# Turnings of the probabilities at the end of a step, scores of four heads before scores of eight

### What does this kernel compute?

```python
h = layernorm(emb + (graph @ emb) @ dense_w + dense_b)          # emb: token + segment + position
# attention on layernorm(h): scores inside a band of 32 to each side, 0 elsewhere in the row of 128
band = [sum(Q * roll(K, -d)) where 0 <= pos + d < N else 0  for d in -32..32]
attn = softmax(pad(band, N))
h = h + (attn @ V) @ Wo + bo
# experts on layernorm(h): top 2 of 8 by router logits, softmax over the two
h = h + sum(weight_k * (gelu(x @ Wi[e_k] + bi[e_k]) @ Wo_ffn[e_k] + bo[e_k]))
```

### Which lines change?

In an even step TensorE now makes the third q/k product and the router's product before the output product, and all three turnings of the probabilities come last. In an odd step the output product comes after the third q/k product and after the turning of `x`; the first turning follows it, and the second and third follow the value product. The scores of a sequence are made in a first group of four heads and a second of eight (before: eight, then four). Ring order, ScalarE's evictions, and VectorE's `residual2` and `low` are moved to match.

```diff
--- before.py
+++ after.py
@@ -21,7 +21,7 @@
 NP = B // 2
 SLOT = HALF + S
 PITCH = NH * SLOT
-HEAD_PAIRS = ((0, 4), (4, 6))
+HEAD_PAIRS = ((0, 2), (2, 6))
 NE, F = 8, 768
 FC = F // P
 T = B * S
@@ -52,9 +52,9 @@
         q = [("qk", p + 1, 3 * odd + i) for i in range(3)]
         u = [("turn", t, i) for i in range(3)] if t >= 0 else [None] * 3
         if odd:
-            row = [q[0], ("v", s - 1, 1), q[1], ("v", s, 0), u[0], q[2], u[1], ("v", s, 1), u[2]]
+            row = [q[0], ("v", s - 1, 1), q[1], ("v", s, 0), q[2], u[0], ("v", s, 1), u[1], u[2]]
         else:
-            row = [q[0], q[1], ("v", s, 0), u[0], q[2], u[1], u[2]]
+            row = [q[0], q[1], ("v", s, 0), q[2], u[0], u[1], u[2]]
         order += [x for x in row if x]
     order += [("v", B - 2, 0), ("v", B - 2, 1), ("v", B - 1, 0)]
     order += [("turn", B - 3, i) for i in range(3)] + [("v", B - 1, 1)]
@@ -719,9 +719,9 @@
                         x2_t(q)
                     if s >= 1:
                         fill(s - 1)
-                        turned(s - 1, 0)
                     qk(p + 1, 2)
                     if s >= 1:
+                        turned(s - 1, 0)
                         turned(s - 1, 2)
                     if a + 1 < NP:
                         segment(2 * a + 2)
@@ -1016,13 +1016,13 @@
                     if s >= 1:
                         normalise(s - 1)
                     values(s, 0)
-                    if t >= 0:
-                        residual2(t)
                     if a < NP:
                         norm0(a)
                         stat1(a)
                     if q >= 0:
                         take_logits(q)
+                    if t >= 0:
+                        residual2(t)
                     if s >= 1:
                         turned(s - 1, 1)
                 else:
@@ -1033,11 +1033,11 @@
                     if a < NP:
                         x_parts(a)
                     values(s, 0)
+                    if a < NP:
+                        low(a)
                     if t >= 0:
                         residual2(t)
                     turned(s - 1, 1)
-                    if a < NP:
-                        low(a)
                     if s in PLACE_AT:
                         place(PLACE_AT[s], False, True)
                     if s in CHOOSE_AT:
@@ -1280,16 +1280,14 @@
                     if q >= 0:
                         turn_x2(q, min(a + 1, NP), len([s_ for s_ in PLACE_AT if s_ < s]))
                     values(s, 0)
+                    qk(p + 1, 2)
+                    if q >= 0:
+                        router(q)
                     if t >= 0:
                         output(t)
                     if s >= 1:
-                        turn_prob(s - 1, 0)
-                    qk(p + 1, 2)
-                    if q >= 0:
-                        router(q)
-                    if s >= 1:
-                        turn_prob(s - 1, 1)
-                        turn_prob(s - 1, 2)
+                        for u in range(3):
+                            turn_prob(s - 1, u)
                 else:
                     qk(p + 1, 3)
                     if s in PLACE_AT:
@@ -1297,16 +1295,16 @@
                     values(s - 1, 1)
                     qk(p + 1, 4)
                     values(s, 0)
-                    if t >= 0:
-                        output(t)
-                    turn_prob(s - 1, 0)
                     qk(p + 1, 5)
-                    turn_prob(s - 1, 1)
                     if a < NP:
                         if s in PLACE_AT:
                             pe.wait_ge(rank_free, PLACE_AT[s] + 1)
                         turn_x(a, max(q + 1, 0))
+                    if t >= 0:
+                        output(t)
+                    turn_prob(s - 1, 0)
                     values(s, 1)
+                    turn_prob(s - 1, 1)
                     turn_prob(s - 1, 2)
             scores(B - 2, 0)
             for u in range(3):
```

### What does the profiler show before the change?

How to read it: one execution, slowest core, us unless ns; L and a number is a source line. 1 busy time by engine, 2 the same in 40 slices (tenths; PEclk the granted TensorE clock), 3 DMA queues, 4 the chain that set the end, 5 groups by cost and what they waited for, 6 DMA issues and landing times.

```text
span 901.9 us, 19640 instructions
## 1 busy us (share of the span) xinstructions
PE 785.8 (87%) x6264; PEld 734.1 (81%) x6264; DVE 545.9 (61%) x1435; ACT 442.4 (49%) x873; POOL 469.3 (52%) x466
## 2 busy tenths in 40 slices
PE   2378999999999999999899961499999999999995
PEld 1377888988898889888898851399999999999994
DVE  3644657565867576666765576655555555555553
ACT  3125555665555555655555533344444444444441
POOL 4454442545265546575534456446655566566543
PEclk9989999999999999999999976699999999999998
DMA  9134445554555566557545788488533333333210
GB/s 201 44 85 132 127 120 158 150 143 114 150 167 117 124 150 166 128 114 141 147 119 128 161 186 172 144 211 222 82 55 54 56 51 53 53 54 55 36 16 1
DMA packets 167099, 103.42 MB, mean 115 GB/s; under 512 B 76651, under 2 KB 154669, under 8 KB 167003
## 3 DMA queue, kind: packets, MB, share of 16 engines
q1 hardware_dynamic: 148874, 81.89, 37.0%
q0 software_dynamic: 17216, 17.92, 11.5%
q10 hardware_dynamic: 912, 2.36, 1.0%
HBM read 52.45 MB, written 51.28 MB: 115 GB/s over the span
## 4 chain that ended last, share of the span: by engine, by line
PE 72%; DVE 9%; ACT 6%; DMA 5%; issue 4%; POOL 2%; SPq 1%; POOLq 0%; DVEq 0%; ACTq 0%
PE ps_h L1596 14%; PE ps_y L1619 14%; PE ps_r L1155 11%; PE ps_hT L1608 5%; PE ps_r L1189 5%; PE ps_s L1179 4%; PE ps_r L1163 4%; PE ps_o L1204 3%; PE ps_o L1212 3%; PE ps_m L1134 3%; PE ps_m L1126 2%; DMA prob<-shear 2%; DVE prob L882 2%; DVE band_sum L872 2%; ACT prob L631 2%
## 5 line engine op out<-in xcount | busy, mean ns | idle before, releaser
L1465 POOL DMA_INDIRECT out_rows<-ffn_yw,ffn_pair x71 | 112.0, 1577 | 115.4 <-DMA out_rows<-ffn_yw,ffn_pair 68.8
L1596 PE MATMUL ps_h<-w_in_all,ffn_xT 128*128 (+1 forms) x710 | 144.1, 349 | 0.6 <-issue 0.5
L1596 PEld LDWEIGHTS ps_h<-w_in_all,ffn_xT 128*128 128x128 f32 (+1 forms) x710 | 114.4, 191 | 18.1 <-issue 1.2
L1539 DVE TENSOR_TENSOR ffn_y_part<-ps_y,ffn_out_b 128x192 f32<-128x192 f32 x71 | 25.4, 358 | 130.4 <-PE ps_y L1619 130.4
L1503 ACT ACTIVATE ffn_hT_hi<-ps_hT 128x512 fp32r<-128x512 f32 (+1 forms) x142 | 61.9, 489 | 83.0 <-PE ps_hT L1608 83.0
L1495 ACT ACTIVATE ffn_h<-ps_h 128x768 f32<-128x768 f32 x71 | 57.7, 813 | 80.2 <-PE ps_h L1596 79.1
L463 POOL TENSOR_TENSOR prob<-prob,band_max 128x780 f32<-128x780 f32 x32 | 49.5, 1546 | 89.6 <-DVE band_max L867 89.6
L1619 PE MATMUL ps_y<-w_out,ffn_hT_hi 128*128 x426 | 93.0, 354 | 0.7 <-ACT ffn_hT_hi L1503 0.7
L1453 POOL DMA_INDIRECT ffn_x<-x_rows,ffn_pair x71 | 77.3, 1088 | 28.0 <-issue 20.1
L1189 PE MATMUL ps_r<-ident,prob 128*128 128x128 f32 x384 | 57.8, 282 | 29.0 <-DVE prob L882 26.3
L1189 PEld LDWEIGHTS ps_r<-ident,prob 128*128 128x128 f32 x384 | 45.2, 147 | 38.3 <-issue 34.9
(11 more groups left out here) (179 smaller groups left out, 1651.4 us busy)
## 6 DMA issues: line engine op xcount, KB each, us to landing
shear<-score SPq DMA_DIRECT2D x32, 768.0 KB, 5.1
prob<-shear SPq DMA_DIRECT2D x32, 390.0 KB, 4.2
w_in_all<-w_up SPq DMA_DIRECT2D x8, 1152.0 KB
w_out<-in_wout SPq DMA_DIRECT2D x8, 576.0 KB, 12.6
up_raw<-in_wi SPq DMA_DIRECT2D x8, 384.0 KB
w_up<-up_hi SPq DMA_DIRECT2D x8, 384.0 KB
w_up<-up_raw SPq DMA_DIRECT2D x8, 384.0 KB
w_up<-up_hi SPq DMA_DIRECT2D x16, 192.0 KB
```

The source lines that it names most:

```text
L1465: pool.indirect_dma_start(out, bass.IndirectOffsetOnAxis(ap=token(t), axis=0), yw[t % 3][:], None, bounds_check=T - 1, oob_is_err=False, c ...
L1596: mm = pe.matmul(ps_h[t % 2][:, c0:c1], xT[k][0:n, cx, :], w_in[0:n, bass.ds(e, 1), cw, c0:c1].rearrange("p o f -> p (o f)"), start=i == 0 ...
```

### How fast was the old version?

| what | value |
|---|---|
| time, median of 3 runs | 905.93 us (900.87 to 907.22) |
| profiled execution: time / span | 903.76 us / 901.9 us |
| TensorE matmul busy, share of the span | 785.8 us (87%) |
| VectorE / ScalarE / GpSimd busy | 545.9 / 442.4 / 469.3 us |
| mean granted TensorE clock | 0.965 of full speed |
| TensorE busy from 120 to 240 us / 240 to 360 us / 360 to 480 us | 114.37 / 113.98 / 113.16 us of 120 us |

### What happened to the run time?

Slower: a run takes 1.6% more time than it did.

The changed kernel took 920.40 us (median of 4 runs, 915.53 to 921.94) against 906.49 us for the kernel before; the ratio is 1.0158, with a 95% interval of 1.0101 to 1.0215. The change made the kernel slower.

The account below looks back on a forecast made before the run. TensorE was taken to set the attention loop's pace, losing time mainly waiting for VectorE's normalising. 905.93 - 15 (even steps) + 21 (odd steps) = 912 us, with 897 to 921 us in 8 of 10 cases.

Parts of the forecast that it names:

- The even step: On TensorE, q/k product and router ahead of the output product cover the turnings' wait: 1.0 us each, 15 us gained.
- The scores: Four heads first are copied sooner, but VectorE's later residual holds the second weighing back about as much: counted as nothing.
- The odd step: TensorE stands 1.5 us for x before its turning, output product queued behind, in 14 steps: 21 us lost.
- The way to the other side: Half the odd-step stall lost, late bands holding steps anyway, and 7.0 us score waits saved: 896 us; over 1% faster 0.18.

### Why was the prediction right in its direction and short in its size?

The forecast was 912 us, within 897 to 921 us, with "within 1%" as the likeliest outcome; the kernel took 920.40 us, 1.58% slower (1.01% to 2.15%). The direction came out; the outcome given the best chance did not come, and the time lies at the upper edge of the range.

**The main cause.** In the odd steps the change put the turning of x ahead of the output product on TensorE. x is made by VectorE behind the normalising of the probabilities, so TensorE reaches the turning 1.9 us too early and stands there, with about 2 us of ready work (the output product) queued behind the wait. The 14 waits add up to 28.2 us in the trace. Making x earlier on VectorE, with TensorE's order left as changed, brought the kernel from 920.4 to 891.4 us; moving only the turning of x back behind the output product brought it to 897.2 us. Both are about 1% faster than the kernel before, measured beside them at 904.0 us (0.989 and 0.992 of it), where the changed kernel took 1.016 of the kernel before.

**The even step: right in mechanism, its price partly by luck.** The prediction said that a q/k product and the router's product, put ahead of the output product, would cover the wait for the normalised probabilities, for 1.0 us a step and 15 us in all. The usual even step fell from 15.66 to 14.62 us, and the 15 even steps by 13.1 us: the first became 1.8 us longer, the other 14 fell by 14.9 us together. The price of 1.0 us was the mean of 18 waits, 18.4 us in all; but four of these, 6.0 us together, stand in odd steps, and the 14 in even steps average 0.89 us. That the mean came so near the 1.04 us of the usual step is luck. With this part alone the kernel took 892.56 us, about 11 us less than the kernel before.

**The scores: right.** The prediction counted four heads first as nothing, because VectorE's later residual would hold the second weighing back in exchange. The waits for copied scores (7.0 us before, 1.9 us after) became waits of the weighing (4.1 us in 13), and with the old order put back the kernel took 921.3 us, its usual steps unchanged.

**The odd step: right in mechanism, too small in size.** This is the step of the prediction that missed: it priced TensorE's stand at 1.5 us in each of 14 steps, 21 us. The usual odd step became 1.91 us longer and the 15 odd steps together 29.1 us. Measured per step, the stand is 1.91 us instead of 1.5 us. Three things were left out:

- The chain to x was taken over as it stood in the trace before, from the value product's start at 313.68 us to the end of x at 317.48 us: 3.80 us. After the change it takes 326.29 - 322.20 = 4.09 us, mainly because one small operation of VectorE, L874 (the denominator of the softmax), takes 0.51 instead of 0.17 us. It runs from 323.58 to 324.09 us while GpSimd works on L452 from 323.04 to 324.07 us; before, the same operation of GpSimd had ended at 314.71 us, ahead of L874 at 315.07 us. The shift of the step laid the two over each other (rows below). In the traces of the six kernels of this case L874 runs 192 times: 40 of these took over 0.3 us, and each of the 40 ended within 0.04 us of an elementwise operation of GpSimd. The Trainium skill says, in "SBUF — State Buffer", section "Who interferes with whom", that a VectorE instruction with two SBUF inputs contends with a GpSimd instruction that reads SBUF; the trace agrees, L874 has two such inputs and ends when L452 does.
- The q/k product was taken as 1.28 us. From the end of the value product at 323.24 to its own end at 324.43 us it is 1.19 us, so TensorE arrives 0.1 us earlier still. 0.3 + 0.1 makes 1.5 into 1.9 us.
- Three odd steps lost far more than the usual 1.91 us: 4.5, 3.5 and 3.1 us. In each the granted clock of TensorE was down behind the wait (0.90 to 0.91 over the whole step, 1.00 in the same steps before). The first of them also waited 1.2 us at the second weighing. The last waited 3.8 us for x. Its band, the diagonal of the scores that a DMA reads back for the softmax, came late (VectorE stood 2.55 us for it), but that put the start of the normalising only 0.3 us later in the step than usual. The larger part is again the chain to x: from the start of the normalising it took 5.30 instead of 3.71 us, as L874, L881 and L837 took 0.77, 0.77 and 1.39 us instead of 0.51, 0.17 and 0.66 us, under operations of GpSimd.

The two operations before (first two rows) and after the change:

```profile
313.69 1.02 POOL L452 TENSOR_TENSOR h_res<-h,attn_bo 128x384 f32<-128x384 f32 x1
315.07 0.17 DVE L874 SCALAR_TENSOR_TENSOR denom<-e_zero,band_sum 128x12 f32<-128x12 f32 x1
...
323.04 1.03 POOL L452 TENSOR_TENSOR h_res<-h,attn_bo 128x384 f32<-128x384 f32 x1
323.58 0.51 DVE L874 SCALAR_TENSOR_TENSOR denom<-e_zero,band_sum 128x12 f32<-128x12 f32 x1
```

Over the loop the even steps' term was a little too high (15 us for 13.1 measured) and the odd steps' too low (21 us for 29.1 measured); both errors put the forecast below the measured time.

**The way to the other side: it came in one step.** The prediction's strongest rival was that half of the odd step's stall is given back, since steps whose band comes late are held by that transfer anyway. In the first odd step it came: the turning of the probabilities had waited 2.42 us before, the turning of x waited 2.00 us after, and the step became 0.4 us shorter. In the step with the latest band it did not: 2.09 us before, 3.81 us after, and the step became 3.1 us longer, for x stands behind the same normalising and its own making comes on top. In 11 of the other 12 steps TensorE had not waited for the probabilities at all, so nothing was there to give back.

### What carries over to other kernels?

When work is moved forward to fill a wait, look up the last input of everything that is moved, the small things too: here a turning of 0.5 us, moved ahead of ready work of 2 us, took back twice what the rest of the change had gained. An engine that works through its list in order is best given the work whose inputs are ready first; where a late input is made from values that were ready long ago, its producer can be moved instead. A small wait covered by such a move is worth only its own length, while the new one is measured against a chain on another engine, and that chain can itself be stretched when a third engine's work comes to lie over it.

### What did the runs show of the hardware that was not expected?

The same wait of about 1.9 us was mostly harmless to TensorE's clock, but not always. Granted clock of the changed kernel in five odd steps (stretch, its length, PE busy, PEclk, then DMA share and GB/s):

```profile
96.46:115.09 18.63, 15.43 (x122) 0.91 0.41 111
190.92:206.92 16.00, 13.82 (x123) 1.00 0.46 133
221.53:239.13 17.60, 15.42 (x122) 0.90 0.42 110
253.75:269.76 16.01, 14.12 (x131) 1.00 0.46 134
437.79:457.36 19.57, 15.50 (x123) 0.91 0.43 111
```

In the third of them TensorE stood 1.92 us before the turning of x, as in the second and the fourth within 0.3 us, and the work behind it ran slow:

```profile
232.81 1.12 PE L1144 MATMUL ps_m<-ident,x 128*128 128x128 f32 x4 [1.92 <-DVE x L785]
233.72 3.30 PE L1212 MATMUL ps_o<-w_o,oT 128*128 128x192 f32 x12
```

From 232.81 to 237.10 us the mean granted clock was 0.61 of full speed, so most of that stretch ran at 1.2 GHz, the lower of the clock's two levels; the output product took 3.30 instead of 2.12 us. In the other two such steps it took 3.41 and 3.53 us. The three output products alone cost 1.29 + 1.18 + 1.41 = 3.9 us beyond the usual ones. In the same three steps the kernel before ran at a granted clock of 1.00. Behind the first two steps of the loop, a step at a granted clock below 0.97 appears only in the two kernels in which the turning of x waits ahead of the output product: 3 in the changed kernel, 4 in the one with the old score order. What decides between the steps with the same wait was not tried and stays open.

The second surprise is how far GpSimd's work stretches VectorE's. In the run that made x before the normalising, the two operations of L837 took 2.27 us instead of 0.66, and the copy behind them 0.93 instead of 0.23 us, while GpSimd worked nearly without a pause from 303.01 to 306.12 us. In the traces of the kernel before and of the changed kernel, from 60 us on, one operation of L837 took 0.37 to 0.42 us wherever no elementwise operation of GpSimd lay over it, and 1.05 to 1.06 us in the one place of each where one did. That run still took only 891.4 us: VectorE had stood idle at this place in the kernel before (1.57 us ahead of L872), and took the longer operations there.
